# Attention with the product with V four steps behind the scores instead of two

**Profiler page.** How to read it: one execution, slowest core, us unless ns; L and a number is a source line. 1 busy time by engine, 2 the same in 40 slices (tenths; PEclk the granted TensorE clock), 3 DMA queues, 4 the chain that set the end, 5 groups by cost and what they waited for, 6 DMA issues and landing times.

```text
span 2370.4 us, 36449 instructions; the slowest of 8 cores (2356.0 to 2370.4 us)
## 1 busy us (share of the span) xinstructions
PE 2123.2 (90%) x10431; PEld 802.5 (34%) x10636; DVE 1300.6 (55%) x2451; ACT 1652.7 (70%) x1988; POOL 172.1 (7%) x266
## 2 busy tenths in 40 slices
PE   2799999999958779979999899998999989799998
PEld 1344444444412222223232232322322322344444
DVE  3465656656446564554465275464555531676766
ACT  1454544545458759979989889988899899645551
POOL 2010100000001100000000000000000000111110
PEclk9899999999979989999999999999999999899999
DMA  9796886857453641331331421412322253454451
GB/s 203 205 268 187 237 255 178 268 193 232 160 169 107 152 128 54 116 103 54 99 93 59 147 72 54 143 60 93 112 72 94 76 122 110 142 161 155 150 166 55
DMA packets 122606, 326.31 MB, mean 138 GB/s; under 512 B 10928, under 2 KB 47920, under 8 KB 118832
## 3 DMA queue, kind: packets, MB, share of 16 engines
q1 hardware_dynamic: 84208, 201.79, 28.9%
q0 software_dynamic: 38208, 122.17, 17.2%
HBM read 235.84 MB, written 96.47 MB: 140 GB/s over the span
## 4 chain that ended last, share of the span: by engine, by line
PE 55%; ACT 16%; DVE 12%; issue 9%; DMA 5%; another core or an unknown queue 1%; DVEq 0%; ACTq 0%; SPq 0%; POOLq 0%
ACT Pb L806 13%; PE psS L595 9%; PE psS L497 9%; PE pb L529 8%; PE pb L611 8%; PE pb L625 7%; PE pb L612 6%; PE pb L674 2%; DMA wfb<-WfT 2%; PE psS L481 1%; ACT hT L817 1%; PE psS L515 1%; DMA masks<-mask 1%; DVE cx L1020 1%; DMA xn<-xn_dram 1%
## 5 line engine op out<-in xcount | busy, mean ns | idle before, releaser
L806 ACT ACTIVATE Pb<-psS,bias 128x1024 bf16<-128x1024 f32 (+3 forms) x1280 | 1172.8, 990 | 183.0 <-PE psS L597 171.3
L611 PE MATMUL pb<-Pb,Vsb 128*128 128x512 bf16 (+3 forms) x1257 | 444.9, 354 | 56.7 <-DVE cx L1020 22.5
L595 PE MATMUL psS<-Q_sb,Ksb 64*128 64x512 bf16 (+3 forms) x1280 | 456.6, 357 | 30.4 <-ACT Pb L806 11.9
L612 PE MATMUL pb<-Pb,Vsb 128*128 128x512 bf16 (+3 forms) x1273 | 447.9, 352 | 14.1 <-DVE cx L1020 11.4
L597 PE MATMUL psS<-Q_sb,Ksb 64*128 64x512 bf16 (+3 forms) x1280 | 458.9, 359 | 0.0
L625 PE MATMUL pb<-xn,wfc 128*128 128x512 bf16 x938 | 338.0, 391 | 34.4 <-DMA xn<-xn_dram 22.0
L1055 DVE TENSOR_TENSOR Pb<-Pb,masks 128x256 bf16<-128x256 bf16 x512 | 147.0, 289 | 350.7 <-ACT Pb L806 347.6
L595 PEld LDWEIGHTS psS<-Q_sb,Ksb 64*128 64x128 bf16 x1280 | 118.6, 93 | 507.5 <-issue 498.2
L497 PE MATMUL psS<-xnT,Wk_sb 128*128 128x512 bf16 x998 | 238.6, 391 | 41.1 <-DMA masks<-mask 24.9
L529 PE MATMUL pb<-Wv_sb,xnT 128*128 128x512 bf16 x1000 | 229.2, 379 | 1.3
L674 PE MATMUL pb<-wpp,hT 128*128 128x512 bf16 x1003 | 226.6, 380 | 3.0 <-ACT hT L817 1.9
(11 more groups left out here) (121 smaller groups left out, 2039.4 us busy)
## 6 DMA issues: line engine op xcount, KB each, us to landing
xt<-x_kv SPq DMA_DIRECT2D x64, 512.0 KB, 10.6
z_dram<-zst SPq DMA_DIRECT2D x128, 256.0 KB, 2.4
zb<-z_dram POOLq DMA_DIRECT2D x64, 512.0 KB, 4.5
V_dram<-Vst SPq DMA_DIRECT2D x16, 1536.0 KB, 14.9
Vsb<-V_dram SPq DMA_DIRECT2D x32, 768.0 KB, 7.6
tab<-tabk SPq DMA_DIRECT2D x16, 1024.0 KB, 8.1
gt<-WfT POOLq DMA_DIRECT2D x32, 512.0 KB, 9.3
K_dram<-kr SPq DMA_DIRECT2D x64, 256.0 KB, 5.3
```

Source lines behind the costliest of these rows:

```text
L595: e.matmul(b[:, 128 * a:512], Ksb[0:64, 128 * kc:128 * (kc + 1)], Q_sb[0:64, qc + 128 * a:qc + 512], start=True, stop=True)
L611: e.matmul(cA[:, 128 * a:512], Vsb[:, 192 * kc:192 * kc + 128], P[:, 128 * a:512], start=first, stop=last)
L612: e.matmul(cB[:, 128 * a:512], Vsb[:, 192 * kc + 64:192 * kc + 192], P[:, 512 + 128 * a:1024], start=first, stop=last).then_inc(s_pv, 1)
L806: e.activation(out=Pb[G % 3][:].rearrange("p (h t) -> p h t", h=2)[:, :, 128 * a:512], in_=psS[G % 2][:].rearrange("p (h t) -> p h t", h=2 ...
```

**Timings so far.**

| | before |
|---|---|
| median of 3 runs | 2372.88 us (2367.93 to 2542.36) |
| the profiled execution's own time | 2371.98 us |
| its span, slowest core | 2370.4 us |
| TensorE busy | 2123.2 us (90%) |
| ScalarE busy | 1652.7 us (70%) |
| VectorE busy | 1300.6 us (55%) |
| attention, first to last exponential's start | 670.3 to 2014.7 us |
| exponentials (line 806) | 1280, 1172.8 us busy, 183.0 us idle before them |
| masks (line 1055) | 512, 147.0 us busy |

**Task.**

```python
xn = layernorm(x)
Q, K, V = xn @ Wq + bq, xn @ Wk + bk, xn @ Wv + bv
Q, K = rope_pair(Q, K)                       # then 16 heads of 64
scores = where(causal, -inf, Q @ K.T)
s = (softmax(scores / 8) @ V) @ Wo + bo
h = gelu(xn @ ternary(W_fc).T)               # 1024 -> 4096
g = silu(layernorm(h) @ ternary(W_proj).T)   # 4096 -> 1024
out = x + s * g
```

**Patch.** The distance between a step's scores and its product with V, which was 2 steps, becomes a constant `LAG = 4`. P gets LAG + 1 = 5 buffers instead of 3, and the exponential waits for the product with V of 5 steps before instead of 3. The copies of a finished unit move from step 1 to step 3 of the next unit, its normalization from steps 2 to 13 to steps 4 to 15. The W_fc products are spread over steps 64 to 1183 by slots: one slot a step, and ten at step 2 of a unit before, six at step 4 of a unit after. The number of products is the same; each slot stood for 0.746 of a product (1024 over 1372 slots) and now stands for 0.813 (1024 over 1260). The score buffers in PSUM remain two.

```diff
+LAG = 4
-    Pb = [sbB(f"Pb{i}", [128, 1024], BF16) for i in range(3)]
+    Pb = [sbB(f"Pb{i}", [128, 1024], BF16) for i in range(LAG + 1)]
...
-        return 0 if not FILL0 <= G < FILL1 else 10 if k == 2 else 1
+        return 0 if not FILL0 <= G < FILL1 else 6 if k == LAG else 1
...
-            P = Pb[G % 3]
+            P = Pb[G % (LAG + 1)]
...
-        for G in range(NSTEP + 2):
+        for G in range(NSTEP + LAG):
             if G < NSTEP:
                 scores(G)
                 for k in range(FILL[G], FILL[G + 1]):
                     ffn_in(k)
-            if G >= 2:
-                weigh(G - 2)
+            if G >= LAG:
+                weigh(G - LAG)
...
-            if G >= 3:
-                e.wait_ge(s_pv, G - 2)
-            e.activation(out=Pb[G % 3][:].rearrange("p (h t) -> p h t", h=2)[:, :, 128 * a:512],
+            if G > LAG:
+                e.wait_ge(s_pv, G - LAG)
+            e.activation(out=Pb[G % (LAG + 1)][:].rearrange("p (h t) -> p h t", h=2)[:, :, 128 * a:512],
...
-            if u and k == 1:
+            if u and k == LAG - 1:
                 unit_copy(u - 1)
...
-            if u and 2 <= k < 14:
-                unit_norm(u - 1, k - 2)
+            if u and LAG <= k < LAG + 12:
+                unit_norm(u - 1, k - LAG)
```

More of the change, by code:

```diff
@@ L1051, in vector_program @@
                 e.wait_ge(s_ex, G + 1)
-                P = Pb[G % 3][:].rearrange("p (h t) -> p h t", h=2)[:, :, 128 * a:128 * (a + 1)]
+                P = Pb[G % (LAG + 1)][:].rearrange("p (h t) -> p h t", h=2)[:, :, 128 * a:128 * (a + 1)]
                 i = kc % 4
```

**Effect.** Slower: a run takes 1.2% more time than it did.

The change made the kernel slower. The ratio of after to before is 1.0125, with a 95% interval of 1.0077 to 1.0172: about 30 us on 2370 us. The runs of after took 2399.14 and 2400.77 us, those of before 2367.93 and 2372.88 us. (Each kernel had two more runs, in which the cores of one die or both ran at a lower clock; they are left out.)

The account below looks back on a forecast made before the run. TensorE was taken to set the pace in attention, with ScalarE having hardly any slack. Moved products, +16 us, and shorter mask waits, -11 us, summed to +5 us: 2376 us, range 2352 to 2396 us.

Parts of the forecast that it names:

- TensorE sets the pace, so moved products cost their full time: In attention, 74 products moved from boundary waits into ordinary steps without room, 0.216 us each: +16 us.
- The gap at the boundary moves and does not shrink: Between units, the 33.9 us of waits for context copies move two steps on with the copy, not shortened.
- Less waiting for masks, -11 us: Products with V waiting for masks, 18.9 us: short ones, 8.6 us, go, and 2 us of the long one.
- the sum took the distance itself to cost nothing but the wait it moves: In attention, the sum held only +16 us for moved products and -11 us for mask waits.
- The clock as the way to a slower end: Longer boundary gaps lower TensorE's clock; 4% of attention's 1345 us gives about 2425 us; slower by over 2%: chance 0.04.

**Why the prediction was wrong.**

The forecast was a sum of +5 us, no change, and 2376 us within 2352 to 2396 us. Measured was 1.25% slower (0.77% to 1.72%), with runs at 2399 and 2401 us. The main cause of the loss is the share of W_fc products at a unit's start: ten slots had become six (a slot is a share of one product). With the ten slots put back and everything else of the change kept, the kernel took 1.0010 of the time before (0.9986 to 1.0035). That term was foreseen. What the sum missed is the distance's own cost, 13.0 us in the middle part of attention (steps 160 to 1119), which comes from different widths on TensorE and ScalarE at the diagonal; and it counted on 11 us from shorter waits for masks, where the change as made gained 4.3 us.

**TensorE sets the pace, so moved products cost their full time: right, and in the middle part in size too.** The forecast had 74 products of 0.216 us, taken from where TensorE stands waiting for the context copies and put into steps without room: +16 us. (Worked out again they are 72 products; the 16 us stay.) With six slots instead of ten, the kernel with distance 4 took 16.4 us more in steps 160 to 1119 (1020.6 against 1004.2 us). With distance 2 the same edit took 19.6 us more there and made the whole kernel 0.92% slower (0.59% to 1.24%), 22 us. By the ratios to the kernel before, 1.0125 and 1.0010, the edit costs about 27 us of the whole time at distance 4; their intervals are too wide to tell that from 16. The work is the same; only its cover is gone. TensorE's waits for the copies went from 34.5 to 49.6 us. In the kernel before, a step with one W_fc product took 0.216 us longer than one without, at a granted clock of 1.00 (from 1004 to 1009 us). The Trainium skill, "TensorE: Matmul & The Clock Gate", section "Wait — 56ns, not 53.3ns?", gives 215.7 ns from start to start for a matmul of 512 columns at full clock; the trace agrees, with 0.216 us as the difference between a step with a product and one without.

**The gap at the boundary moves and does not shrink: right.** With distance 4 and ten slots, the waits for the copies came to 34.5 us in all, against 33.9 us before. The copies start when the unit's last product with V is done, and with two score buffers ScalarE cannot run further ahead while they last. Five P buffers alone changed nothing (ratio 1.0000, 0.9972 to 1.0027).

**Less waiting for masks, -11 us: right in direction, too large for the change as made.** The short waits for masks went, from 8.6 us in all to 1.5 us (what remains of 18.9 and 16.3 us without the longest wait of each). But the longest, forecast to lose 2 us, took 14.8 us where it had taken 10.3 us. Of these waits, 14.8 of 18.0 us on core 0 lie in the first 160 steps, where VectorE also waits for the ternary weights' transfers, and 1.4 us in steps 160 to 1119. In the first 160 steps distance 4 with ten slots gained 10.2 us with narrow and 10.8 us with full-width diagonal steps. In the change as made the gain was 4.3 us, and two executions of the same order of work differed by 4.6 us there, so its size is known to a few us only.

**The step that failed: the sum took the distance itself to cost nothing but the wait it moves.** With ten slots, as before, it costs 13.0 us in steps 160 to 1119 (1004.2 us with distance 4, 991.2 us before). A step on the diagonal leaves out up to three quarters of its queries, and with a distance TensorE multiplies the P of an older step beside the scores of a new one. At the unit's end the products are wider than the exponentials beside them, and ScalarE waits; at the next unit's start they are narrower, and TensorE waits. Two steps each way became four. This is TensorE at the start of unit 15 with distance 4 and ten slots (timeline; the second matmul of each pair and the W_fc products left out):

```profile
1286.91 0.39 PE L596 MATMUL psS<-Q_sb,Ksb 64*128 64x512 bf16 x1
...
1287.46 0.22 PE L612 MATMUL pb<-Pb,Vsb 128*128 128x128 bf16 x1
...
1287.67 0.39 PE L596 MATMUL psS<-Q_sb,Ksb 64*128 64x512 bf16 x1
...
1288.22 0.22 PE L612 MATMUL pb<-Pb,Vsb 128*128 128x128 bf16 x1
...
1288.72 0.37 PE L596 MATMUL psS<-Q_sb,Ksb 64*128 64x512 bf16 x1 [0.23 <-ACT Pb L807]
...
1289.04 0.23 PE L612 MATMUL pb<-Pb,Vsb 128*128 128x128 bf16 x1
...
1289.72 0.37 PE L596 MATMUL psS<-Q_sb,Ksb 64*128 64x512 bf16 x1 [0.39 <-ACT Pb L807]
...
1290.73 0.37 PE L596 MATMUL psS<-Q_sb,Ksb 64*128 64x512 bf16 x1 [0.18 <-ACT Pb L807]
```

The scores are 512 wide and the products 128: TensorE is done early and waits three times, 0.80 us in all, for an exponential that takes 1.0 us. The kernel before, at the same place:

```profile
1289.15 0.37 PE L595 MATMUL psS<-Q_sb,Ksb 64*128 64x512 bf16 x1
...
1289.91 0.39 PE L595 MATMUL psS<-Q_sb,Ksb 64*128 64x512 bf16 x1
...
1290.95 0.37 PE L595 MATMUL psS<-Q_sb,Ksb 64*128 64x512 bf16 x1 [0.22 <-ACT Pb L806]
```

One wait of 0.22 us. By the starts of the exponentials the added time shows at the unit's end: the last 13 steps ahead of unit 15 took 10.05 us before and 10.61 us with distance 4 and ten slots. Over the 18 units of 32 steps and more in the middle part, the last 16 steps took 9.0 us longer in all, the first 12 steps 0.9 us and those between 0.5 us; the six units of 16 steps, which lie on the diagonal throughout, took 2.7 us longer. So TensorE does more at the unit's end, where its steps get longer, and can't get it back at the next unit's start, where ScalarE holds the steps at 1.0 us and TensorE stands still.

The waits of TensorE in steps 160 to 1119 add up to the same. These are those of core 0, whose traces lack no matmul record there; on core 4, the slowest before, some 90 are missing there, and the profile has 66 short waits without a releaser in their stead. Before:

```profile
PE pb L611 <- DVE cx L1020: 21.5, 24, 1.5
PE pb L625 <- DMA xn<-xn_dram: 20.3, 3, 7.5
PE psS L595 <- ACT Pb L806: 7.3, 22, 0.4
PE pb L611 <- DVE Pb L1055: 1.4, 6, 0.3
```

With distance 4 and ten slots:

```profile
PE pb L612 <- DVE cx L1021: 23.9, 24, 2.2
PE pb L626 <- DMA xn<-xn_dram: 20.4, 3, 7.6
PE psS L596 <- ACT Pb L807: 19.1, 72, 0.4
```

The change as made:

```profile
PE pb L612 <- DVE cx L1021: 36.6, 24, 2.4
PE pb L626 <- DMA xn<-xn_dram: 21.5, 3, 9.4
PE psS L596 <- ACT Pb L807: 18.5, 72, 0.4
```

The distance adds 11.8 us of waits for ScalarE and 2.4 us of waits for the copies and takes 1.4 us of waits for masks away, 12.8 us in all against the 13.0 us that it costs. Six slots then add 12.7 us of waits for the copies, of the 16.4 us that they cost.

Two experiments bear on the cause. With every step at full width, distance 4 cost 1.0 us in place of 13.0 us, and the waits of scores for ScalarE, 28.1 us with distance 4, fell to 1.9 us. With a second W_fc product offered in the four steps at the unit's start, those waits fell from 28.1 to 13.2 us, the middle part got 6.0 us shorter and the kernel's ratio fell from 1.0010 to 0.9967.

The account of the measured loss, in steps 160 to 1119: 16.4 us from the six slots and 13.0 us from the distance make the 29.4 us. Outside them the change gives 3.7 us back (4.3 us less and 0.6 us more). The 25.7 us that remain are means of the eight cores; the slowest core's span grew by 27.2 us.

**The clock as the way to a slower end: did not happen.** The median clock of the dies was 0.964 and 0.968 after and 0.967 on both before.

What stays open: why six slots cost 19.6 us at distance 2 and 16.4 us at distance 4 (the waits for the copies on core 0 end near 37 us in both, but start from 21.5 us at distance 2 and 23.9 us at distance 4), and how much of the early gain the change as made keeps.

**What to carry to other kernels.**

Where one engine sets the pace and stands still at fixed places, count the filler work under those waits: here, taking it out was paid in full elsewhere, even though each ordinary step changed by only 0.014 us (0.067 of a product of 0.216 us). A longer software distance pairs the work of one step with that of another, so look at where step sizes change: balance per step at distance 2 can be imbalance at distance 4, first against one engine and then against the other. The wait for the one pair of accumulators was not shortened by the longer distance; only its place moved, and the filler has to move with it in full. Compare parts of a stage and not only whole times: distance 4 with ten slots took 1.0010 of the time before, and that hid 13.0 us lost in one part and 10.2 us gained in another.

**What the runs showed of the hardware that was not expected.**

Exponentials of 128 x 1024 whose scores lie ready start 1.005 us apart, though each is recorded with a median of 1.113 us: two neighbours overlap by 0.108 us. The prediction had about 1.0 us from three of them; the runs give the third digit. The Trainium skill, "ScalarE: Activation LUTs", section "What ACT_TABLE_LOAD costs", puts one ACTIVATE with a bias from a `[128,1]` operand at about 280 ns and 0.833 ns for each element; an estimate from it for 1024 elements is 1.13 us. The same section has back-to-back ACTIVATEs overlap by about 93 ns, which makes the estimate of the pitch 1.04 us. The trace agrees with both within 4% (1.113 and 1.005 us). It is the pitch, and not the record's length, that has to be held against another engine's step.
